# Half of the pair blocks of a DLRM tower turned round: batch on partitions, w as the moving operand, sums over l by VectorE

**Profile.** One profiled execution on the slowest core, in us unless ns is written; L12 is line 12 of the kernel. 1 busy time (PEld: TensorE's weight loads), 2 busy tenths in 40 slices (PEclk: granted clock), 3 DMA queues, 4 the chain that ended last, 5 costly groups with the idle time before them and its releaser, 6 DMA issues. The chain is left out here.

```text
span 261.8 us, 4650 instructions
## 1 busy us (share of the span) xinstructions
PE 229.0 (87%) x1752; PEld 140.5 (54%) x1752; DVE 161.1 (62%) x271; ACT 26.2 (10%) x63; POOL 121.4 (46%) x133
## 2 busy tenths in 40 slices
PE   0134987869999999999899999999999999997796
PEld 0022534546566566566446586746665665664284
DVE  3003325675788878888867442556888788888101
ACT  0030101101110100100113112100100001000011
POOL 4777777777777777777777776000000000000000
PEclk9999579999999999999999999999999999999799
DMA  4999999953221111111111111000000000000000
GB/s 83 186 180 208 185 199 211 194 158 78 61 52 37 32 25 25 32 27 28 25 30 27 28 26 30 4 0 3 0 0 3 0 3 1 3 0 3 0 0 0
DMA packets 40887, 14.30 MB, mean 55 GB/s; under 512 B 37793, under 2 KB 38305, under 8 KB 40866
## 3 DMA queue, kind: packets, MB, share of 16 engines
q1 hardware_dynamic: 33890, 9.51, 19.5%
q0 software_dynamic: 4096, 4.20, 8.4%
q10 hardware_dynamic: 2880, 0.30, 1.1%
HBM read 14.00 MB, written 0.00 MB: 53 GB/s over the span
## 5 line engine op out<-in xcount | busy, mean ns | idle before, releaser
L396 DVE TENSOR_TENSOR products<-slots,e_pairs 128x512 f32<-128x512 f32 x224 | 137.6, 682 | 55.1 <-PE slots L491 54.6
L313 POOL DMA_INDIRECT gathered<-in_tbl,ids_sb x128 | 120.9, 945 | 40.1 <-issue 37.2
L491 PE MATMUL slots<-e_pairs,weights 64*128 64x256 f32 x896 | 112.9, 391 | 0.0
L491 PEld LDWEIGHTS slots<-e_pairs,weights 64*128 64x128 f32 x896 | 86.5, 189 | 23.8 <-issue 16.8
L467 PE MATMUL z_ps<-products,selector 128*32 128x512 f32 x448 | 56.5, 620 | 4.3 <-DVE products L396 3.6
L410 DVE TENSOR_TENSOR left_products<-slots,e_pairs 128x512 f32<-128x512 f32 x32 | 20.5, 684 | 27.0 <-PE slots L513 27.0
L477 PE MATMUL slots<-identity,gathered 128*128 128x128 f32 x64 | 15.7, 320 | 19.0 <-DMA gathered<-in_tbl,ids_sb 19.0
L467 PEld LDWEIGHTS z_ps<-products,selector 128*32 128x32 f32 x448 | 12.6, 112 | 34.2 <-issue 23.4
L339 ACT ACTIVATE e_pairs<-slots 128x256 f32<-128x256 f32 x32 | 12.3, 384 | 163.0 <-PE slots L477 163.0
L477 PEld LDWEIGHTS slots<-identity,gathered 128*128 128x128 f32 x64 | 7.0, 145 | 36.7 <-issue 18.9
L557 PE MATMUL slots<-z_sb,w_sb 128*128 128x256 f32 x64 | 14.3, 382 | 0.8 <-ACT z_sb L352 0.8
(11 more groups left out here) (28 smaller groups left out, 21.7 us busy)
## 6 DMA issues: line engine op xcount, KB each, us to landing
weights<-in_L_rec_w SPq DMA_DIRECT2D x48, 128.0 KB
gathered<-in_tbl,ids_sb POOLq DMA_INDIRECT x128, 2.5
w_sb<-in_W_top SPq DMA_DIRECT2D x48, 4.0 KB
weights<-in_L_rec_w SPq DMA_DIRECT2D x10, 64.0 KB
weights<-in_L_rec_w SPq DMA_DIRECT2D x6, 96.0 KB
w_sb<-in_W_top SPq DMA_DIRECT2D x1, 512.0 KB
w_sb<-in_W_top SPq DMA_DIRECT2D x32, 2.0 KB
w_sb<-in_W_top SPq DMA_DIRECT2D x8, 48.0 KB
```

Of the source, the lines that this page charges most:

```text
L313: pool.indirect_dma_start(out=gathered[:, x % GATHER_RING, t, f, :], out_offset=None, in_=tables[2 * m + f], in_offset=bass.IndirectOffset ...
L396: nc.vector.tensor_tensor(products[:, e % PRODUCT_RING, :].rearrange("p (c b) -> p c b", c=2), slot(s, odd).rearrange("p (c b) -> p c b", ...
L491: last = nc.tensor.matmul(slot(s, odd)[:, HALF * c:HALF * c + HALF], weights[half:half + 64, place(i, 2 * m):place(i, 2 * m) + 2, :].rearr ...
```

**Old kernel.**

- median of 3 runs: 261.23 us (260.26 to 263.56)
- profiled execution: 263.61 us, span 261.8 us
- TensorE busy: 229.0 us, 87% of the span
- VectorE busy: 161.1 us, 62%
- GpSimd busy (gathers): 121.4 us, 46%
- ScalarE busy: 26.2 us, 10%
- mean granted TensorE clock: 0.97 of full speed

**Computes.**

```python
e = jnp.stack([tbl_0[ids[:, 0]], ..., tbl_31[ids[:, 31]]], axis=1)    # 512 x 32 x 64
p = e[:, ids_x, :]                                   # pairs i < j, 496 of them
q = e[:, ids_y, :]
pw = jnp.einsum('bpi,pij->bpj', p, w)                # w: 496 x 64 x 64
z = jnp.einsum('bpj,bpj->bp', pw, q)                 # 512 x 496
h = jnp.concatenate([z, dense_ctx], axis=1)          # 512 x 512
h = jnp.maximum(h @ W_top1 + b_top1, 0.0)            # 512
h = jnp.maximum(h @ W_top2 + b_top2, 0.0)            # 256
y = h @ W_top3
```

**Modification.** Of the pair blocks, those in `ROWS_FROM` (32 "duos" of each half, as many as the 32 "items" that stay as they were) are computed with the operands exchanged: 64x128 of `e_pairs` is stationary, and four fields of w side by side, 64x256, are moving. The slot then has the batch on partitions and (tile, field, l) free. VectorE multiplies it with `gathered`, which already has the batch on partitions, into `rows`, and a `tensor_reduce` over l, also on VectorE, writes 8 sums per partition into `row_sums`. Four transposes of a half's `row_sums` bring them into the layout of z (`rows_z`). For the second half VectorE copies that result, and its part of the first dense layer is issued ahead of the last selector sums. `z_ps` takes one PSUM bank instead of two, the slots are 7 instead of 6, the ring of products has 12 places instead of 16 and the leftovers have no ring of their own, and the order interleaves items and duos so that four items of the second half come after the last duo. The gather into a buffer for the second half waits also for the last product that reads it. Paths for ScalarE and GpSimd as reducers exist, but no reduction is given to them.

```diff
-SLOTS = 6
-PRODUCT_RING = 16
-LEFT_RING = 8
+SLOTS = 7
+PRODUCT_RING = 12
+ROW_RING = 12
-SUM_LAG = 4
+SUM_LAG = 2
+REDUCE_LAG = 2
+ROWS_FROM = {0: 3, 1: 3, 2: 5, 3: 6, 4: 7}
+REDUCERS = ("dve",) * 8
+LATE_REDUCERS = ("dve",) * 8
...
+def by_rows(g, v):
+    return v in ROWS_FROM and g >= ROWS_FROM[v]
...
+def duos_of_half():
+    return [(g, 2 * v + c) for g in range(MS // 2) for v in range(g) if by_rows(g, v) for c in range(2)]
...
+    def after_work():
+        nonlocal placed, reduced
+        placed += 1
+        while 2 * items - SUM_LAG - summed >= SUM_BATCH:
+            sums(SUM_BATCH)
+        due.append(2 * duos)
+        while reduced < due[max(0, placed - REDUCE_LAG)]:
+            steps.append(("reduce", reduced))
+            reduced += 1
+        if dense and reduced >= UNITS + 4 and summed >= ENTRIES:
+            steps.append(dense.pop(0))
...
+        if can_item and can_duo:
+            left_items, left_duos = 2 * len(ITEMS) - items, 2 * len(DUOS) - duos
+            turn += left_duos / (left_duos + max(left_items - 4, 0))
+            work = "duo" if turn >= 1 else "item"
+            turn -= work == "duo"
...
+    steps += dense
+    steps += [("rows_z", 1)] + [("dense_1_rows", 1, n) for n in range(N1 // P)]
+    while summed < 2 * items:
+        sums(min(SUM_BATCH, 2 * items - summed))
...
@@ gpsimd @@
                     wait_filled(pool, ("fields", *divmod(x - GATHER_RING, MS)))
+                    users = [s for s in STEPS if s[0] == "duo" and s[1] == h - 1 and DUOS[s[2]][0] == m // 2]
+                    if users:
+                        wait_product(pool, users[-1], 1)
...
@@ vector @@
+                elif s[0] == "duo":
+                    h, g = s[1], DUOS[s[2]][0]
+
+                    dve.wait_ge(fields_ready, MS * h + 2 * g + 2)
+                    fields = gathered[:, 2 * g:2 * g + 2, :, :, :].rearrange("p s t f k -> p t s (f k)")
+                    for odd in range(2):
+                        u = unit(s, odd)
+                        if u >= ROW_RING:
+                            who = reducer(u - ROW_RING)
+                            dve.wait_ge(rows_reduced[who], reduced_by(who, u - ROW_RING) + 1)
                         wait_filled(dve, s, odd)
                         nc.vector.tensor_tensor(
+                            rows[:, u % ROW_RING, :, :, :].rearrange("p t (s f) k -> p t s (f k)", s=2),
+                            slot(s, odd).rearrange("p (t s k) -> p t s k", t=TILES, s=2), fields, ALU.mult
                         ).then_inc(products_ready, 1)
+                elif s[0] == "reduce" and reducer(s[1]) == "dve":
+                    u = s[1]
+                    wait_product(dve, *of_unit(u))
+                    nc.vector.tensor_reduce(row_sums_of(u), rows[:, u % ROW_RING, :, :, :], mybir.AxisListType.X,
+                                            ALU.add).then_inc(rows_reduced["dve"], 1)
...
@@ tensor @@
+                elif s[0] == "duo":
+                    h, (g, a) = s[1], DUOS[s[2]]
+                    pe.wait_ge(weights_loaded[range_of(2 * g)], 16 * loads_of(range_of(2 * g)))
+                    pe.wait_ge(fields_ready, MS * h + a + 1)
+                    for t in range(TILES):
+                        for odd in range(2):
+                            i, half = 2 * a + odd, 64 * odd
+                            if t == 0:
+                                free_slot(slot_at[s, odd])
+                            last = nc.tensor.matmul(
+                                slot(s, odd)[:, HALF * t:HALF * t + HALF],
+                                e_pairs[half:half + 64, a, HALF * h + P * t:HALF * h + P * t + P],
+                                weights[half:half + 64, place(i, 4 * g):place(i, 4 * g) + 4, :].rearrange(
+                                    "k j l -> k (j l)"), start=True, stop=True)
...
+                elif s[0] == "rows_z":
...
+                    for c in range(2):
+                        for t in range(TILES):
+                            last = nc.tensor.transpose(slot(s)[:, HALF * c + P * t:HALF * c + P * t + P],
+                                                       row_sums[:, h, t, P * c:P * c + P], identity[:])
```

More of the change, by code:

```diff
@@ L43, in pair @@
     return i * (FIELDS - 1) - i * (i - 1) // 2 + j - i - 1
[L46 to L68, removed]
-    return at
@@ L72, in rows_of_w1, with items_of_half @@
-def rows_of_w1():
-    at, runs = places_of_z(), []
+def by_rows(g, v):
+    return v in ROWS_FROM and g >= ROWS_FROM[v]
+def items_of_half():
+    items = []
+    for g in range(MS // 2):
+        for m in (2 * g, 2 * g + 1):
+            items += [("quad", m, v) for v in range(g) if not by_rows(g, v)]
+        items.append(("left", 2 * g + 1))
+    return items
+def duos_of_half():
+    return [(g, 2 * v + c) for g in range(MS // 2) for v in range(g) if by_rows(g, v) for c in range(2)]
+ITEMS = items_of_half()
@@ new lines, with places_of_items, columns_of_rows @@
+DUOS = duos_of_half()
+ENTRIES = 2 * len(ITEMS)
+UNITS = 2 * len(DUOS)
+assert len(ITEMS) == 32 and len(DUOS) == 32
+def places_of_items():
+    at = {}
+    for q in (0, 2):
+        mine = [s for n, s in enumerate(ITEMS) if 2 * (n % 2) == q]
+        mine.sort(key=lambda s: (1, s[1]) if s[0] == "left" else (0, s[2], s[1]))
+        for k, s in enumerate(mine):
+            at[s] = q, 2 * k
+        assert len(mine) == 16
+    return at
+def columns_of_rows():
+    at, used = {}, 0
+    for v, g in ROWS_FROM.items():
+        for i in range(4 * v, 4 * v + 4):
+            at[i] = g, used
+            used += FIELDS - 4 * g
+    assert used == 256
+    return at
@@ L75, in rows_of_w1, with runs_of_w1 @@
+def runs_of_w1():
+    at, runs, empty = places_of_items(), [], []
     for i in range(FIELDS - 2):
         a = i // 2
[L77 to L98, removed]
+        for q in (0, 2):
+            mine = [s for s in ITEMS if s[0] == "quad" and s[2] == a // 2 and at[s][0] == q]
+            for k, s in enumerate(sorted(mine, key=lambda s: s[1])):
+                row, to = pair(i, 2 * s[1]), 32 * (q + i % 2) + at[s][1]
+                if k and runs[-1][0] + runs[-1][1] == row and runs[-1][3] + runs[-1][1] == to:
+                    runs[-1][1] += 2
+                else:
+                    runs.append([row, 2, 0, to, a % 2])
@@ new lines, in runs_of_w1 @@
+    for s in ITEMS:
+        if s[0] == "left":
+            m, (q, r) = s[1], at[s]
+            for odd in range(2):
+                runs.append([pair(2 * m - 2 + odd, 2 * m), 2, 0, 32 * (q + odd) + r, 1 - odd])
+                runs.append([pair(2 * m - 2 + 2 * odd, 2 * m - 1 + 2 * odd), 1, 0, 32 * (q + odd) + r + 1, odd])
+                empty.append((q + odd, r))
+    for i, (g, first) in columns_of_rows().items():
+        row, left = pair(i, 4 * g), FIELDS - 4 * g
+        while left:
+            k = min(left, P - first % P)
+            runs.append([row, k, 1, first % P, first // P])
+            row, left, first = row + k, left - k, first + k
@@ new lines, in runs_of_w1, with reducer @@
+    for k, (q, r) in enumerate(empty):
+        runs.append([N1 - DENSE + k, 1, 0, 32 * q + r, q % 2])
+    covered = [(bank, p + e, c) for _, k, bank, p, c in runs for e in range(k)]
+    assert sorted(covered) == [(b, p, c) for b in range(2) for p in range(P) for c in range(2)]
+    assert sorted(row + e for row, k, *_ in runs for e in range(k)) == list(range(N1))
+    return runs, empty
+def reducer(u):
+    if u >= 2 * UNITS - 4:
+        return "dve"
+    return REDUCERS[u % 8] if u < UNITS + LATE else LATE_REDUCERS[u % 8]
@@ L101, in schedule, with moved_free @@
 def schedule():
     steps, clock = [], 0.0
-    taken = made = summed = left_made = left_summed = cleared = 0
+    taken = items = duos = summed = cleared = reduced = placed = 0
+    dense = [("rows_z", 0)] + [("dense_1", 0, n) for n in range(N1 // P)]
+    dense += [("dense_2", 0, n) for n in range(N2 // P)] + [("dense_3", 0)]
+    turn = 0.0
+    def moved_free():
+        x = taken - 4
+        return x < 0 or x % 2 == 0 or items > len(ITEMS) * (x // MS) + ITEMS.index(("left", x % MS))
     def take_fields():
@@ L118, in sums @@
     def sums(count):
-        nonlocal summed, left_summed, cleared
+        nonlocal summed, cleared
         h = summed // ENTRIES
@@ L130, in sums @@
         if summed == ENTRIES * (h + 1):
-            assert left_summed == 4 * (h + 1)
             steps.append(("copy_z", h))
[L134 to L145, removed]
-            take_fields()
[L147 to L163, removed]
@@ new lines, in schedule @@
+    due = [0]
+    while items < 2 * len(ITEMS) or duos < 2 * len(DUOS):
+        if taken < HALVES * MS and clock >= FIRST_LANDED + LANDED_EVERY * taken and moved_free():
+            take_fields()
+            continue
+        can_item = items < 2 * len(ITEMS) and taken > MS * (items // 32) + (
+            ITEMS[items % 32][1])
+        can_duo = duos < 2 * len(DUOS) and taken > MS * (duos // 32) + 2 * DUOS[duos % 32][0] + 1
```

(172 more changed lines are left out.)

129 lines of the change are left out of this document (51 added, 78 removed).

**Outcome.** The edit cost 13.5% of the run time.

The changed kernel takes 297.34 us (median of 4 runs, 295.67 to 297.66) against 261.42 us for the kernel before (median of 4 as well): a ratio of 1.1351, 95% interval 1.1265 to 1.1436. The forecast way was right, its range of 271 to 292 us was not.

What follows compares the result with a forecast made beforehand. The prediction took TensorE as the limit before and VectorE, with 230 us of work, after the change. It summed 60 us of start, 208 of work, 3 of waits and 13 of tail to 284 us, likeliest 282, range 271 to 292 us.

Steps and rivals of the forecast that it cites:

- forecast way: Whole kernel: slower than the kernel before by over 2%, chance 0.91.
- TensorE's share: TensorE: half of the selector sums go, about 33 us less work, leaving about 196 us of 229.
- The price of a reduction: VectorE: each of 128 new reductions over l costs 0.58 us, 74 us in all.
- the total of 230 us: VectorE's whole work: 156 us for 256 products plus 74 us for 128 reductions.
- A way to a time no slower than before: 0.485 us per reduction, VectorE full at 40 us: 259 us; chances 0.06 within 2%, 0.03 faster by over 2%.
- Work after the first 60 us: VectorE: 208 us of products and reductions left after 60 us, running without a break to 268 us.
- 2 us off: Early stretch: VectorE's full load could start somewhat sooner, so 282 us instead of 284 us.
- plus about 3 us of waits: VectorE after 60 us: waits add about 3 us to its otherwise unbroken work.
- about 13 us: Chain behind the last product: 17.5 us before, about 13 us after, with fewer sums and half the first dense layer there.

**Why the direction was right and the time too low.**

**The main cause: VectorE's additional passes.** The change adds 128 reductions on VectorE, 0.595 us each back to back, 76 us of work for an engine that already had 256 passes. With the reductions left out the changed kernel took 239.4 us instead of 297.3 us; with 62 of the 128 made by ScalarE it took 264.65 us. The rest of the change gains 22 us (261.3 to 239.4 us) as long as nothing is added to VectorE, but it is bought with 58 us. That VectorE would become the limit, and that the kernel would end far above the 261 us, was forecast and holds.

**TensorE's share** was put at 33 us less busy time, 196 us instead of 229 us. Without the reductions it was busy 207.4 us, 22 us less; where the other 11 us went stays open. The forecast of the time did not hang on it, as VectorE set the time.

**The price of a reduction** was put at 0.58 us between two neighbours (0.485 us for a memset, 0.61 us for a product). It is 0.595 us: 2 us more over 128 of them. The 256 products were put at 0.61 us, from eight of them in 4.88 us. That figure includes the end of the last record; their spacing in a full stretch is 0.595 us too, 4 us less in all. Two wrong prices thus partly cancelled; that the total of 230 us comes so near to 384 times 0.595 us, 228 us, is luck in part.

A way to a time no slower than before had been seen as well, with 0.485 us for a reduction and VectorE full from 40 us on; neither came true.

The Trainium skill, "VectorE: DVE Perf Modes", section "The TRN2 errata — SBUF-src ops pay a fixed extra latency per instruction", puts an operation from SBUF to SBUF at 58 cycles plus its elements at 0.96 GHz; for 512 elements this gives an estimate of 594 ns. The trace agrees for the spacing of two passes, while one record lasts 683 ns. The same table has 120 cycles for a source in PSUM, by which the estimate would be 658 ns; the products read PSUM and follow one another at the same 0.595 us, so there the measurement decides.

**Work after the first 60 us**: forecast 208 us, measured 207 us (276.73 - 60 - 9.95 us of breaks). What the landing of gathers and weights lets through early was sized well: 22 us of passes by 60 us were forecast, and 38 of the 384 were made, 22.6 us at 0.595 us each. The forecast then took 2 us off because VectorE might start its full load sooner. The load did become full by about 50 us (windows of the changed kernel: from:to, length, busy us of TensorE, its weight loads, VectorE, ScalarE and GpSimd):

```profile
40.00:50.00 10.00, 6.82 (x48) 4.04 (x50) 4.54 (x8) 1.15 (x3) 7.56 (x9) 0.92 1.03 201
50.00:60.00 10.00, 10.00 (x78) 6.51 (x75) 9.55 (x17) 1.15 (x3) 7.56 (x9) 0.91 0.61 141
```

But VectorE had done little by then, 4.54 us from 40 to 50 us against 6.03 us in the kernel before, so the 2 us were not gained.

**Step that failed: "plus about 3 us of waits".** It was 9.95 us. 7.73 us come between 172 and 185 us. There the first half's dense layers, in pieces of up to 2 us of TensorE, stand behind every single block, and TensorE is slower than VectorE: from 176 to 180 us it is busy all the time, VectorE only 1.20 us.

```profile
176.00:180.00 4.00, 4.00 (x24) 3.15 (x23) 1.20 (x3) 1.51 (x4) 0.00 (x0) 1.00 0.00 0
```

With the pieces placed after every fourth block, 5.54 us of breaks were left and VectorE finished 4.4 us sooner. The other 2.2 us are two breaks at 76 and 94 us behind selector matmuls at a reduced clock. The order in the diff said where the dense pieces go; the sum took TensorE's slack as an average over the whole.

**Step that failed: "about 13 us" behind the last product.** It was 18.9 us to the end of the span, no better than the 19.1 us of the kernel before. A part of the miss is bookkeeping: the forecast started from 17.5 us before, which is where the chain of waits ends, and the span went on for another 1.6 us in either kernel. Chain against chain it was 17.3 us instead of 13 us. The forecast took half of the first dense layer out of the tail. But VectorE makes its last four products before it copies the turned sums, and both halves of the layer are behind that copy: 5.18 us and 3.72 us, 8.9 us together, where the kernel before had 7.14 us. With the copy given to ScalarE the stretch behind the last product took 17.4 us. A part of the 5.18 us is clock: TensorE was busy 1.18 us from 274 to 278 us, and the windows of the changed kernel (columns as above, then the granted clock) show 0.50 right after.

```profile
274.00:278.00 4.00, 1.18 (x5) 0.92 (x6) 3.33 (x6) 0.00 (x0) 0.00 (x0) 0.89 0.00 0
278.00:280.00 2.00, 2.00 (x6) 1.61 (x5) 0.00 (x0) 0.00 (x0) 0.00 (x0) 0.50 0.00 0
```

The 16 records of the other part, of the same size, take 3.72 us, so by this estimate the clock accounts for at most 1.5 us. No run held the clock up here, so how much of it is the clock's stays open.

**Span and time.** The sum ended with the chain of waits. The span is 1.6 us longer, and the time of an execution 1.8 us more again (261.8 and 263.61 us before, 295.6 and 297.45 us after). All together: 282 + 2 (nothing gained by the early load) - 1 (work after 60 us, both prices in it) + 7 (waits) + 6 (behind the last product, the 1.6 us in it) = 296 us of span, measured 295.6 us, and 1.8 us more is 297.8 us of time, measured 297.45 us.

**What to carry to other kernels.**

Moving work from the full engine to the second one can pay only until the second one is full. Here the rest of the change gave 22 us and the reductions on VectorE cost 58 us, and the count of full-width passes times the spacing of two such passes in a full stretch showed the way of it before the run. Nearly half of the reductions on a third engine, ScalarE, brought the time back to 264.65 us, 1.2% above the kernel before; no run turned fewer blocks, so whether a smaller share would be a gain is not shown. Make that sum per stretch, not over the whole kernel: pieces that are bunched in the issue order (the dense layers) make the other engine the limit for a while. And a piece taken out of the tail is only out if its last input comes from an engine that is done with it in time.

**What had not been expected of the hardware.**

TensorE's busy time is no measure of its work when it is starved: the same 1496 records took 207.4 us without the reductions, at a mean granted clock of 0.99, and 233.1 us with them, at 0.95. With both traces cut into slices of 2 us, and the busy time of each slice times what its granted clock was short of full speed added up, the clock comes to 1.7 us and 12.7 us. By this estimate it is about 11 of the 26 us; the rest was not taken apart. In three stretches read here, from 71.9 and from 278 us in the changed kernel and from 171 us in the one with its dense pieces spread out, TensorE had waited for VectorE and then ran at the 1.2 GHz level or near it; in the first and the third VectorE then waited for TensorE in its turn. It was not so everywhere: TensorE waited 0.98 us before 153.7 us and 0.35 us before 157.8 us, and the 16 selector records that followed took 1.93 us. Windows of the changed kernel, with its selector matmuls from 71.91 us on, behind a wait of 1.25 us for products:

```profile
68.00:71.90 3.90, 2.27 (x12) 1.17 (x10) 3.90 (x8) 0.76 (x2) 2.83 (x3) 1.00 0.20 36
71.90:75.20 3.30, 3.29 (x18) 0.63 (x18) 3.30 (x6) 0.00 (x0) 2.57 (x3) 0.56 0.21 39
75.20:78.00 2.80, 2.80 (x27) 2.37 (x24) 1.55 (x4) 0.00 (x0) 2.15 (x3) 0.91 0.39 102
```

Sixteen selector records took 3.33 us there at a granted clock of 0.56 and 1.90 us near the end at 1.00, and VectorE waited 1.25 us from 75.4 us on.

ScalarE's sum over 64 elements shows as two records, the copy (242 ns) and a read of the accumulator (187 ns), and eight such pairs, one reduction, take 2.0 us. The Trainium skill, "VectorE: DVE Perf Modes", same table, has 224 cycles plus the elements at 1.2 GHz for ScalarE from SBUF, an estimate of 240 ns for 64: the trace agrees for the first of the two records. The second comes on top in the records, but they overlap, so that pairs follow one another 0.24 us apart.
